# A hybrid transformer layer: the first expert layer's closing work moved into the decay's block and its steps, and the last step by halves of the heads

## The chip, the cores and the metric

The program runs on one core of a Trainium2 chip. The metric is the device time of one execution in microseconds. The kernel before takes 1095.17 us, the median of three runs (1094.95 to 1095.23).

## What is computed

The input x has 2 sequences of 1024 tokens with 128 features. Four parts are added to it in turn, each behind a layer norm:

```
x = x + attn_a(layernorm(x))   # differential attention, 16 heads
x = x + ffn(layernorm(x))      # first expert layer (m1)
x = x + attn_b(layernorm(x))   # the decay: a linear attention, 16 heads of 64
x = x + ffn(layernorm(x))      # second expert layer (m2), same weights
```

In ffn each token goes to the best 2 of 8 experts (silu(x Wg) * (x Wu), then Wd, width 512), and the two outputs are added by their normalised scores. In attn_b, q and k are elu + 1 of projections, a = sigmoid(x Wa + ba + 2) is one decay per token and head, and each head runs S = a S + k v^T, z = a z + k, out = q S / (q z + eps); the heads' outputs go through Wo.

## The kernel before

The tokens are 16 tiles of 128 rows; X holds them all in SBUF. Tiles 0 to 7 are the first sequence, 8 to 15 the second. Each part is a block: a program order of its own for each of the five engines, with semaphores between them, and at its end a border where all engines meet.

**First expert layer (`moe`, tag m1).** Tokens are sorted into 39 slots of 128 rows by an indirect gather, go through their expert (`up`, `gate`, `down`), and are scattered to DRAM. Then `results_in` loads the two results of each token back into `GB`, in quarters of four tiles, SP for the first choice and ScalarE for the second. ScalarE weighs the second (L1387), VectorE weighs the first and adds it to X (L1561) and adds the second (L1567). Because a decay follows, the block goes on: statistics of X (L1544, L1547), standard deviation on ScalarE (L1392), normalised rows XN on ScalarE (L1398; the last quarter on VectorE, L1577), transposes on TensorE (L1310), copies to XNT on ScalarE (L1403), the logits of decay and next router (L1320), and `zz`, `mz`, `LX` (L1582 to L1587). TensorE runs products in between whose results nobody reads (L1300). SP loads the decay's three projection weights at the end (L2282).

**The decay (`decay_attention`).** Ahead of the steps: `mz` through Exp and Ln (L1957, L1959) gives the log decays `la` of all 16 tiles (L2187); a product with a triangle sums them (L1857), a copy gives `L`, its transpose is copied to `LTS` (L2197), stored to DRAM and loaded back row by row, spread over all partitions, as `LQ` (L1680, L1686), one tile a step, two buffers. The first four heads of tile 0 get their rows by a product instead. Then 16 steps, one tile each, written out one after the other. In a step TensorE's order is fixed: four slots of four heads (`across_chunks` L1775 on the state S, `within_chunk` L1784 on weighted scores), and between them the keys, values and queries of the next tile (L1693, L1714), transposes, the state's products (L1804), and the output projection of the tile before (`project_out`, L1749, into the bank SU). ScalarE makes exp of the decays (`exp_decay`, L1934), Relu and Exp for elu, and PSUM copies. POOL masks (L2009), scales keys (`keys_decayed`, L2018) and state (L2028), divides outputs (L2037) and copies a tile of XNT (L2002). VectorE combines (L2108, L2112), weighs scores (L2099), makes elu, updates S (L2129), and chooses the experts of a finished tile. The last step is followed by the last tile's division, two transposes with copies through one bank, and its projection:

```
                step(NT - 1, (NT - 1) % 2, last=True)
                for c in range(2):
                    outputs_turn(NT - 1, c)

                pe.wait_ge(x_added, NT - 1)
                project_out(NT - 1, 2 * NT - 1)
```

**Second expert layer (m2).** The same function. Its POOL begins with a triangle `tri` and `ones` (L1178 to L1181), which TensorE's first counts wait for (L1224). W3 holds the experts' weights for both layers, loaded once during the first attention.

## Time and profile before

| | us |
|---|---|
| median of three runs | 1095.17 |
| the profiled execution | 1094.31 |
| its span | 1092.6 |
| TensorE busy | 980.7 (90%) |
| VectorE busy | 749.6 (69%) |
| ScalarE busy | 747.8 (68%) |
| POOL busy | 437.8 (40%) |
| mean granted clock | 0.954 |

The span runs from the first to the last instruction; times in rows are us from its start. The first expert layer ends and the decay begins at 649, the steps run from 663 to 937, the second expert layer begins at 944. PE is TensorE's products and PEld its weight loads, DVE is VectorE, ACT ScalarE, POOL GpSimd, SP the engine that issues most DMAs. What stands behind `<-` in brackets ended the idle time in front of a row.

### The profile page before, as it was taken

Reading aid. Unit: us, or ns where it says so; the run is one execution under the profiler, and the core shown is the slowest. Engines: PE = TensorE matmul, PEld = TensorE weight load, DVE = VectorE, ACT = ScalarE, POOL = GpSimd, SP = SyncE. Lnnn points to the kernel's source line nnn. Section 1 sums busy time; section 2 is a strip of 40 time slices with the busy share of each in tenths; the row PEclk is TensorE's granted clock in tenths of the full one; section 3 lists DMA queues with packets and bytes.
Section 4 is the critical chain, followed back from the end, with each engine's and each line's share of the span. In section 5 each row is a group of like instructions: output and inputs, shape, how many; then the busy total and the mean of one; then the engine's idle time right before and its main releaser. Section 6 shows DMA issues by size and latency. Waiting matters only on the chain. (4 is left out here: it accounts for less than half of the span.)

```text
span 1092.6 us, 27303 instructions
## 1 busy us (share of the span) xinstructions
PE 980.7 (90%) x10432; PEld 666.1 (61%) x10432; DVE 749.6 (69%) x1513; ACT 747.8 (68%) x1513; POOL 437.8 (40%) x580
## 2 busy tenths in 40 slices
PE   5889999999999999955999988999999999589993
PEld 3333333333333334555999866888787887479993
DVE  7799999999999998885333265676766766523333
ACT  4658888888888887625666477777677776456663
POOL 3752112222112221134766304555555454267651
PEclk9879999999999999986999989999999999679997
DMA  2343111111111110242111223112121120111124
GB/s 74 94 123 105 32 31 32 41 51 32 31 31 32 35 28 2 89 144 62 48 49 48 75 106 112 58 60 79 41 79 49 70 78 2 40 41 50 47 43 128
DMA packets 40038, 64.73 MB, mean 59 GB/s; under 512 B 10024, under 2 KB 21032, under 8 KB 37992
## 3 DMA queue, kind: packets, MB, share of 16 engines
q1 hardware_dynamic: 31736, 50.14, 14.6%
q0 software_dynamic: 4992, 10.23, 3.5%
q10 hardware_dynamic: 3184, 2.63, 0.8%
q8 instruction: 86, 1.41, 0.6%
q14 instruction: 40, 0.33, 0.1%
HBM read 47.86 MB, written 14.68 MB: 57 GB/s over the span
## 5 line engine op out<-in xcount | busy, mean ns | idle before, releaser
L802 ACT ACTIVATE PB<-S 128x512 f32<-128x512 f32 x576 | 307.9, 597 | 71.8 <-PE S L608 67.0
L908 DVE TENSOR_REDUCE mx<-S 128x2 f32<-128x1024 f32 (+1 forms) x192 | 207.6, 1128 | 6.7 <-PE S L594 6.5
L870 POOL TENSOR_SCALAR_AFFINE_SELECT PB<-PB 128x512 f32<-128x512 f32 x128 | 79.1, 636 | 307.3 <-ACT PB L802 307.2
L643 PE MATMUL PV<-PB,VP 128*32 128x256 f32 (+2 forms) x2432 | 177.7, 379 | 0.0
L1526 DVE TENSOR_TENSOR m_hs<-m_gs,m_UP 128x512 f32<-128x512 f32 x78 | 53.7, 688 | 159.4 <-ACT m_gs L1362 157.3
L608 PE MATMUL S<-W 50*128 50x512 bf16 (+3 forms) x768 | 124.1, 329 | 4.9 <-ACT PB L802 4.2
L594 PE MATMUL S<-W 48*128 48x512 bf16 (+3 forms) x640 | 94.5, 326 | 13.1 <-DVE mx L904 4.9
L1202 POOL DMA_INDIRECT yd_rows<-m_ys,m_target x78 | 76.6, 982 | 60.0 <-DVE m_ys L1533 60.0
L1196 POOL DMA_INDIRECT m_xs<-xn_rows,m_source x78 | 75.8, 972 | 45.4 <-issue 23.2
L643 PEld LDWEIGHTS PV<-PB,VP 128*32 128x32 f32 x2432 | 51.6, 108 | 69.2 <-issue 59.5
L594 PEld LDWEIGHTS S<-W 48*128 48x128 bf16 x640 | 26.8, 94 | 107.2 <-issue 44.2
L1256 PE MATMUL m_GP<-m_xt,m_wgu 128*128 128x128 f32 x624 | 84.8, 280 | 1.8 <-ACT m_xt L1358 1.8
L898 DVE TENSOR_REDUCE mx<-S 128x8 f32<-128x1024 f32 x64 | 78.3, 1223 | 11.1 <-PE S L587 10.0
L1358 ACT ACTIVATE m_xt<-m_XT 128x128 f32<-128x128 f32 x78 | 21.7, 278 | 91.5 <-PE m_XT L1247 91.5
L1256 PE MATMUL m_UP<-m_xt,m_wgu 128*128 128x128 f32 x624 | 84.1, 279 | 0.0
L1265 PE MATMUL m_YP<-W,m_hs 128*128 x624 | 82.6, 275 | 1.2 <-DVE m_ys L1533 1.2
L1368 ACT ACTIVATE m_wgu<-W 128x1024 f32 x78 | 82.6, 1058 | 1.4 <-issue 1.3
L1256 PEld LDWEIGHTS m_GP<-m_xt,m_wgu 128*128 128x128 f32 x624 | 77.8, 196 | 3.1 <-issue 3.1
L1934 ACT ACTIVATE d_DM<-d_LQ,d_nL 128x128 f32<-128x128 f32 x252 | 78.1, 387 | 0.0
L1256 PEld LDWEIGHTS m_UP<-m_xt,m_wgu 128*128 128x128 f32 x624 | 77.7, 196 | 0.0
L1265 PEld LDWEIGHTS m_YP<-W,m_hs 128*128 128x128 f32 x624 | 75.8, 192 | 1.6 <-issue 1.6
L1901 ACT ACTIVATE d_enegs<-d_PA 128x512 f32<-128x512 f32 x64 | 37.8, 591 | 47.7 <-PE d_PA L1693 43.3
(315 smaller groups left out, 1902.7 us busy)
## 6 DMA issues: line engine op xcount, KB each, us to landing
d_LQ<-l_rows SPq DMA_DIRECT2D x15, 1024.0 KB, 5.0
W<-qk_parts SPq DMA_DIRECT2D x210, 32.0 KB
qk_parts<-OT SPq DMA_DIRECT2D x24, 256.0 KB, 3.0
W<-qk_parts SPq DMA_DIRECT2D x30, 96.0 KB
W<-in_L_ffn_w_gate SPq DMA_DIRECT2D x1, 2048.0 KB, 9.6
W<-in_L_ffn_w_up SPq DMA_DIRECT2D x1, 2048.0 KB, 14.6
xn_rows<-m_XN SPq DMA_DIRECT2D x8, 256.0 KB, 2.3
m_GB<-yd_rows SPq DMA_DIRECT2D x8, 256.0 KB, 6.4
```

The source lines that it names most:

```text
L594: ins = nc.tensor.matmul(S1[:, b, a, 256 * k:256 * k + w], QS[base:base + KR, s, h, qb * P:(qb + 1) * P], KS[base:base + KR, s, h, c * 512 ...
L608: ins = nc.tensor.matmul(S2[:, j % 3, col:end], KS[base:base + KM, s, h, kb * P:(kb + 1) * P], QS[base:base + KM, s, h, q0:q0 + end - col] ...
L643: ins = nc.tensor.matmul(PV[32 * u:32 * u + 32, shift + col:shift + end], VP[:, g, kb, u // 2, :], PB[:, slot, col:end], start=(kb == 0 an ...
L802: nc.scalar.activation(PB[:, j % NPB, :], S2[:, j % 3, :], ACT.Exp, scale=SC).then_inc(exp_done, 1)
L870: nc.gpsimd.affine_select(out=tri, in_=tri, compare_op=ALU.is_ge, fill=0.0, base=0, pattern=[[0, U], [1, P]], channel_multiplier=-1).then_ ...
L898: nc.vector.reduce_max(mx[:, g % 2, 2].rearrange("p a h q -> p (a h) q")[:, :, q:q + 2], S1[:, b].rearrange("p a (h j k) -> p (a h) j k", ...
L908: nc.vector.reduce_max(mx[:, g % 2, c, :, heads[0], qb], S1[:, b, :, 0:w], AX.X)\
L1202: pool.indirect_dma_start(out=YD[:, :], out_offset=bass.IndirectOffsetOnAxis(ap=target[:, s:s + 1], axis=0), in_=ys[:, s % YB], in_offset= ...
L1256: last = nc.tensor.matmul(H[:, s % 2, j * P:(j + 1) * P], wgu[:, s % 2, k, j * P:(j + 1) * P], xt[:, s % 2], start=True, stop=True)
L1265: last = nc.tensor.matmul(YP[:, 0:P], hs[:, s % 2, j * P:(j + 1) * P], WD[:, bass.ds(e, 1), j, :].rearrange("p o d -> p (o d)"), start=(j ...
L1368: nc.scalar.activation(wgu[:, s % 2], W3[:, 0:2 * n].rearrange("p (k e f) -> p k e f", k=2, e=E) [:, :, bass.ds(e, 1), :].rearrange("p k o ...
L1934: last = nc.scalar.activation(DM[:, i, j % 2, j // 2], LQ[:, b, h], ACT.Exp, bias=nL[:, t, h:h + 1])
```

## The change

It has three parts.

1. **The first expert layer ends early.** Its block ends when the loads of the results are issued. Weighing, adding, statistics, normalising, transposing and the decays are done in the decay's block, for the first sequence (quarters 0 and 1) ahead of the steps and for the second (quarters 2 and 3) inside steps 0 to 7. XN is made by POOL now. GB and XN lie in the place of the gate and up weights in W3, which are loaded again in steps 10 to 13. The decay's projection weights are loaded with Wo, ahead of the results. The first values are copied by VectorE and not by ScalarE; `Ln` adds the one itself.
2. **The last step by halves of the heads.** In step 15 the state is not updated any more; VectorE divides eight heads at a time, each half is turned into its own bank and copied to its own buffer, and the two half projections add up in a bank of PA.
3. **`tri` and `ones` are made once**, by POOL in the first attention, for both expert layers.

```diff
+                    nc.gpsimd.memset(route["ones"][:], 1.0).then_inc(tri_step, 1)
+                    nc.gpsimd.memset(route["tri"][:], 1.0).then_inc(tri_step, 1)
+                    pool.wait_ge(tri_step, 2)
+                    nc.gpsimd.affine_select(out=route["tri"][:], in_=route["tri"][:], compare_op=ALU.is_gt, fill=0.0, base=0,
+                                            pattern=[[1, P]], channel_multiplier=-1).then_inc(tri_step, 1)
...
-                sp.wait_ge(gathered[NQ - 1][0], 16)
-                prefetch(sp)
...
+        TRF = TR[:].rearrange("p j n -> p (j n)")
+        ROWS_TURNED = (AT[:, 0], AT[:, 1], TRF, TRF)
+        ZP, LP, LTP = (OX[:], TRF), (SU[:], TRF), (AT[:, 0], TRF)
+        LTOT = [bank[:, CPS * H:2 * CPS * H] for bank in LP]
+        LAST_TURNED = (TR[:].rearrange("p j n -> p (j n)"), PA[:, 1])
+        LAST_OUT, LAST_YTS = PA[:, 0], KT[:, NT % 2]
...
+                def store_rows(h):
+                    sp.wait_ge(lt_copied, h + 1)
+                    sp.dma_start(LR.rearrange("(g t) h n -> (t h) g n", g=2)[:, h], LTS[:, h]).then_inc(lt_stored, 16)
+                    sp.wait_ge(lt_stored, 16 * (h + 1))
+
+                store_rows(0)
                 for t in range(NT):
                     if t >= 2:
                         sp.wait_ge(expd_done, (t - 1) * 4)
+                    if t == CPS:
+                        store_rows(1)
+                    if t in (10, 11, 12, 13):
+                        sp.wait_ge(rows_turned, NQ)
+                        front["load_again"](sp, t - 10)
...
+                def rows_turn(q):
+                    for j in range(TQ):
+                        pe.wait_ge(rows_ready, TQ * q + j + 1)
+                        last = nc.tensor.transpose(ROWS_TURNED[q][:, j * P:(j + 1) * P], XN[:, TQ * q + j, :], ident[:])
+                    last.then_inc(rows_turned, 1)
+
+                def decay_logits(q):
+                    pe.wait_ge(turned_copied, q + 1)
+                    for t in range(TQ * q, TQ * q + TQ):
+                        col = t % CPS * HE
+                        last = nc.tensor.matmul(ZP[q // 2][:, col:col + HE], XNT[:, t * P:(t + 1) * P], WAX[:],
+                                                start=True, stop=True)
+                    if q % 2:
+                        last.then_inc(z_done, 1)
+
+                def decays_summed(h):
+                    pe.wait_ge(la_ready, h + 1)
+                    laf = la[:, half(h)].rearrange("p t h -> p (t h)")
+                    nc.tensor.matmul(LP[h][:, 0:CPS * H], triu[:], laf, start=True, stop=True)
+                    nc.tensor.matmul(LTOT[h], ones[:], laf, start=True, stop=True).then_inc(l_done, 1)
+
+                def rows_of_decays(h):
+                    pe.wait_ge(l_ready, h + 1)
+                    nc.tensor.transpose(LTP[h][:, 0:P], L[:, half(h)].rearrange("p t h -> p (t h)"), ident[:])\
+                      .then_inc(lt_done, 1)
+
+                def second_half(t):
+                    pe.wait_ge(kt_copied, (t + 1) * 2 + 2)
+                    if t == 2:
+                        rows_turn(2)
+                    elif t == 3:
+                        rows_turn(3)
+                    elif t == 4:
+                        decay_logits(2)
+                        decay_logits(3)
+                    elif t == 5:
+                        decays_summed(1)
+                    else:
+                        rows_of_decays(1)
+
+                TR_TAKEN = {2: (turned_copied, 3), 3: (turned_copied, 4), 4: (z_taken, 2), 5: (e_ready, 8), 6: (lt_copied, 2)}
...
+                def last_turn(c):
+                    pe.wait_ge(last_yn, c + 1)
+                    if c == 0:
+                        pe.wait_ge(yt_copied, 2 * NT - 2)
+                    for j in range(4):
+                        hp = 4 * c + j
+                        last = nc.tensor.transpose(LAST_TURNED[c][:, j * P:(j + 1) * P], YN[:, hp * P:(hp + 1) * P], ident[:])
+                    last.then_inc(last_turned, 1)
+
+                def last_project(c):
+                    pe.wait_ge(last_copied, c + 1)
+                    for hp in range(4 * c, 4 * c + 4):
+                        ins = nc.tensor.matmul(LAST_OUT[:, 0:D + E], LAST_YTS[:, hp], WOX[:, hp], start=(hp == 0), stop=(hp == HP - 1))
+                    if c == 1:
+                        ins.then_inc(last_out, 1)
...
                     if i == 1:
-                        state(t, b, 0)
+                        if not last:
+                            state(t, b, 0)
...
+                    if last:
+                        last_turn(0)
                     if not first:
-                        project_out(t - 1, t * 2 + 1)
+                        project_out(t - 1, t * 2 + (0 if last else 1))
+                    if 2 <= t <= 6:
+                        second_half(t)
...
+                unread_products(12)
+                pe.wait_ge(weighted, TQ)
+                unread_products(20)
+                rows_turn(0)
+                unread_products(6)
+                decay_logits(0)
                 pe.wait_ge(w_loaded, 16 * 3)
                 keys(0, 0)
+                first_values_of(0)
+                rows_turn(1)
+                keys_turn(0, 0, 0)
+                decay_logits(1)
+                keys_turn(0, 0, 1)
+                for c in range(2):
+                    pe.wait_ge(elu_done, c + 1)
+                    first_queries(c)
+                pe.wait_ge(kt_copied, 2)
+                first_values_of(1)
                 pe.wait_ge(const_d, 5)
-                pe.wait_ge(la_ready, 1)
-                laf = la[:].rearrange("p t h -> p (t h)")
-                nc.tensor.matmul(LP[:, 0:NT * H], triu[:], laf, start=True, stop=True).then_inc(l_done, 1)
                 pe.wait_ge(lab_ready, 1)
+                pe.wait_ge(turned_copied, 2)
                 for h in range(HG):
                     last = nc.tensor.matmul(LR0[:, h * P:(h + 1) * P], laB[:, h], triu[:], start=True, stop=True)
                 last.then_inc(rows_done, 1)
-                pe.wait_ge(l_ready, 1)
-                for g in range(2):
-                    last = nc.tensor.transpose(LTP[:, g * P:(g + 1) * P],
-                                               L[:, 8 * g:8 * g + 8].rearrange("p t h -> p (t h)"), ident[:])
-                last.then_inc(lt_done, 1)
-                first_values_of(0)
-                for c in range(2):
-                    keys_turn(0, 0, c)
-                    first_queries(c)
-                nc.tensor.matmul(TP[:, 0:NT * H], ones[:], laf, start=True, stop=True).then_inc(l_done, 1)
-                pe.wait_ge(kt_copied, 2)
-                first_values_of(1)
+                pe.wait_ge(v_done, 1)
+                decays_summed(0)
+                rows_of_decays(0)
                 pe.wait_ge(lt_copied, 1)
                 pe.wait_ge(expd_done, 1)
                 scores(0, 0, 0)
-                pe.wait_ge(e_ready, 4)
+                pe.wait_ge(z_taken, 1)
+                pe.wait_ge(v_done, 2)
...
+                def second_half(t):
+                    if t == 0:
+                        weigh_results(2)
+                        weigh_results(3)
+                    elif t == 2:
+                        deviations(2, half(1), 4)
+                    elif t == 3:
+                        turned_copy(2)
+                    elif t == 4:
+                        turned_copy(3)
+                    elif t == 5:
+                        decays(1)
+                    elif t == 6:
+                        factors(1)
+
                 def step(t, b, last=False):
...
                     exp_decay(t, b, 1)
+                    second_half(t)
...
+                nc.scalar.activation(gone[:], ident[:, 0:1], ACT.Sqrt)
+                weigh_results(0)
+                deviations(0, quarter(0), 1)
+                weigh_results(1)
+                turned_copy(0)
+                deviations(1, quarter(1), 2)
+                nc.scalar.activation(gone[:], ident[:, 0:1], ACT.Exp)
                 exp_(0, 0, 0)
                 exp_(0, 1, 1)
+                turned_copy(1)
+                kt_copy(0, 0, 0)
+                kt_copy(0, 0, 1)
+                decays(0)
+                exp_(0, 2, 4, done=4)
+                exp_(0, 3, 5, done=5)
...
+                def rows(q, ready):
+                    pool.wait_ge(scale_ready, ready)
+                    for t in range(TQ * q, TQ * q + TQ):
+                        nc.gpsimd.tensor_scalar(XN[:, t], X[:, t], mv[:, t, 0:1], rstd[:, t:t + 1], ALU.subtract, ALU.mult)\
+                          .then_inc(rows_ready, 1)
...
                     mask(t, 2)
-                    if not last:
+                    if t == 2:
+                        rows(2, 3)
+                    if t == CPS - 1:
+                        pool.wait_ge(cut_ready, 4)
+                    if t < NT - 2:
                         keys_decayed(t + 1, 1 - b)
                     mask(t, 3)
-                    if not last:
+                    if t < NT - 2:
                         state_decayed(t + 1, 0)
+                    if t == 2:
+                        rows(3, 3)
...
+                def last_outputs(t, b, c):
+                    q = slice(8 * c, 8 * c + 8)
+                    dve.wait_ge(comb_done, t * 4 + 2 * c + 2)
+                    if c == 0:
+                        dve.wait_ge(yn_done, t)
+                        dve.wait_ge(yt_done, t * 2)
+                    nc.vector.tensor_scalar_add(rd[:, q], O[:, b, q, DH], EPS).then_inc(rd_step, 1)
+                    dve.wait_ge(rd_step, t + 1 + c)
+                    nc.vector.reciprocal(rd[:, q], rd[:, q]).then_inc(rd_ready, 1)
+                    dve.wait_ge(rd_ready, t + 1 + c)
+                    nc.vector.tensor_tensor(YN[:, c * 512:(c + 1) * 512].rearrange("p (h v) -> p h v", v=DH), O[:, b, q, 0:DH],
+                                            rd[:, q].unsqueeze(2).to_broadcast([P, 8, DH]), ALU.mult).then_inc(last_yn, 1)
...
+                def second_half(t, place):
+                    if (t, place) == (0, 1):
+                        add_results(2)
+                    elif (t, place) == (0, 2):
+                        add_results(3)
+                    elif (t, place) == (1, 0):
+                        row_moments(2)
+                    elif (t, place) == (1, 1):
+                        row_moments(3)
+                    elif (t, place) == (2, 1):
+                        row_scales(half(1), 3)
+                    elif (t, place) == (5, 0):
+                        decay_terms(1)
+                    elif (t, place) == (5, 2):
+                        decays(1)
+                    elif (t, place) == (6, 0):
+                        sums_of_decays(1)
+                    elif (t, place) == (7, 0):
+                        rows_copy(1)
+                        cut(1)
```

The bodies of `add_results`, `row_moments`, `row_scales`, `weigh_results`, `deviations`, `turned_copy` and the decay's terms are those of the lines named above, for a quarter or a half of the tiles. VectorE's order ahead of the steps is: add_results, row_moments and row_scales of quarter 0, then of quarter 1, the first two elu, decay_terms(0), first_values_copy(0), decays(0), the broadcast for the first rows, sums_of_decays(0), elu, rows_copy(0), elu, first_values_copy(1), weigh(0, 0), cut(0). In a step of VectorE, `second_half(t, 0)` stands ahead of `combine(t, b, 0)`, `(t, 1)` behind update, moments and choose and ahead of `combine(t, b, 2)`, `(t, 2)` behind `weigh(n, 0)` and ahead of `add_out(t - 1)`. POOL's order ahead of the steps is: constants, rows of quarter 0, the copy of tile 0, rows of quarter 1, the copy of tile 1, the first mask.

## Rows read from the trace of the kernel before

**Rows 1.** Windows, a step: us; PE, PEld, DVE, ACT, POOL busy; PEclk, DMA, GB/s.

```profile
697.40:715.00 17.60, 17.60 (x226) 14.40 (x224) 11.85 (x30) 12.55 (x30) 9.70 (x14) 1.00 0.18 62
```

**Rows 2.** Timeline, a step: start, us, engine, line, out<-in, forms [idle before <-releaser].

```profile
696.57 0.61 PE L1775 MATMUL d_OX<-d_S,d_QT 128*128 128x130 f32 x4
...
703.75 1.90 POOL L2018 TENSOR_TENSOR d_KS<-d_Kn,d_wk 128x1024 f32<-128x1024 f32 x1
...
707.55 0.19 POOL L2007 TENSOR_TENSOR d_gate<-ident 128x1 f32<-128x1 f32 x1 [1.90 <-ACT d_DM L1934]
...
709.95 0.69 PE L1784 MATMUL d_OI<-d_V,d_WB 128*64 128x65 f32 x16
...
713.61 0.61 PE L1775 MATMUL d_OX<-d_S,d_QT 128*128 128x130 f32 x4
```

**Rows 3.** Timeline, the last step's tail.

```profile
930.98 2.12 PE L1749 MATMUL d_SU<-d_WOX,d_YTS 128*128 128x136 f32 x16
...
932.57 1.90 POOL L2037 TENSOR_TENSOR d_YN<-d_O,d_rd 128x1024 f32<-128x1024 f32 x1 [2.98 <-DVE d_rd L2121]
...
937.26 3.97 PE L1749 MATMUL d_SU<-d_WOX,d_YTS 128*128 128x136 f32 x16 [0.73 <-issue]
```

**Rows 4.** Timeline, the decay's row sums copied, and step 0's second group exponentiated.

```profile
655.18 0.41 DVE L2197 COPY d_LTS<-d_AT 128x256 f32<-128x256 f32 x1
...
662.70 1.28 ACT L1934 ACTIVATE d_DM<-d_LQ,d_nL 128x128 f32<-128x128 f32 x4
```

**Rows 5.** Timeline, around the border between the first expert layer and the decay.

```profile
623.95 3.04 PE L1300 MATMUL m_UP<-ident 128*128 128x128 f32 x26
...
648.03 0.28 DVE L1587 TENSOR_TENSOR route_LX<-m_XT,norm_sd 128x128 f32<-128x128 f32 x1
...
649.40 0.42 ACT L1957 ACTIVATE d_O<-d_mz 128x256 f32<-128x256 f32 x1 [2.15 <-PEq L2289]
...
649.84 1.28 ACT L1959 ACT_TABLE_LOAD   x1
```

**Rows 6.** Timeline, the first quarter's sums and moments.

```profile
628.32 1.14 DVE L1561 SCALAR_TENSOR_TENSOR X<-m_GB,m_wts,X 128x128 f32<-128x128 f32 x4 [6.97 <-DMA m_GB<-yd_rows]
...
628.54 2.53 ACT L1387 ACTIVATE m_GB<-m_GB,m_wts 128x128 f32<-128x128 f32 x8 [0.50 <-DMA m_GB<-yd_rows]
...
629.86 0.69 DVE L1567 TENSOR_TENSOR X<-X,m_GB 128x512 f32<-128x512 f32 x1 [0.40 <-ACT m_GB L1387]
...
630.59 0.87 DVE L1544 BATCH_NORM_STATS2 norm_stats<-X 128x6 f32<-128x128 f32 x4
...
631.49 0.38 DVE L1547 BATCH_NORM_AGGREGATE norm_mv<-norm_stats 128x2 f32<-128x6 f32 x4
```

**Rows 7.** Groups by form, POOL: forms, count | busy us, mean ns | idle.

```profile
L881 POOL TENSOR_TENSOR PB<-VP,rs 128x512 f32<-128x512 f32 x7 | 8.1, 1164 | 14.7 <-DVE rs L997 13.8 <-PE S L673 1.0
...
L2002 POOL COPY d_xc<-d_XNT 128x128 f32<-128x128 f32 x14 | 4.1, 292 | 0.0
...
L198 POOL TENSOR_SCALAR a_centre<-ident 128x128 f32<-128x128 f32 x1 | 0.6, 576 | 0.0
```

**Rows 8.** Timeline, a POOL product beside a VectorE one, in the first attention.

```profile
479.26 1.57 POOL L881 TENSOR_TENSOR PB<-VP,rs 128x512 f32<-128x512 f32 x1 [6.44 <-DVE rs L997]
```

**Rows 9.** DMA issues: out<-in, queue, count, KB each, median us to landing.

```profile
d_LQ<-l_rows SPq DMA_DIRECT2D x1, 768.0 KB, 4.3
```

**Rows 10.** Timeline, step 1's first combination.

```profile
680.79 0.43 DVE L2108 TENSOR_TENSOR d_ox<-d_OX,d_eL 128x260 f32<-128x260 f32 x1 [0.79 <-PE d_OI L1784]
```

**Rows 11.** Timeline, the decay's logits.

```profile
644.94 1.92 PE L1320 MATMUL m_XT<-d_WAX,d_XNT 128*128 128x24 f32 x16
```

**Rows 12.** Timeline, the second expert layer's start.

```profile
944.47 0.20 POOL L1178 MEMSET m_tri<- 128x128 bf16 x1 [9.99 <-POOLq L2293]
...
945.12 0.29 PE L1224 MATMUL m_UP<-route_M,m_ones 128*128 128x128 bf16 x1 [3.89 <-POOL m_tri L1181]
```

**Rows 13.** Windows, two microseconds of the first quarter's sums.

```profile
630.00:632.00 2.00, 2.00 (x11) 2.00 (x11) 1.93 (x10) 1.49 (x6) 0.00 (x0) 0.50 0.99 378
```

389 lines of the change are left out of this document (192 added, 197 removed).

## The prediction

> **What bounds the kernel now.** I read the page's busy line first, then the windows by stage, then the timeline of the three places that the change touches, and the waits last. The chain of waits is of little use here: it reaches back only to the block border at 944.47, since each part is a block and a border releases every engine at once. In the windows [rows 1] a middle step of the decay is plain: TensorE is busy 17.60 of 17.60 us at full clock, and every other engine has slack. A step lasts 713.61 - 696.57 = 17.04 us [rows 2], so any TensorE work put into a step is paid in full, and work on another engine is paid once it exceeds that engine's slack there. Outside the steps nothing is full: the last projection takes 3.97 us where the same one took 2.12 six microseconds earlier [rows 3]. So time can come from the stretch between the first expert layer and step 0 (628 to 663) and from the tail (931 to 945), and it can be lost in steps 0 to 6.
>
> I work against the profiled execution (1094.31 us, span 1092.6); the median of the runs is 1095.17, 0.86 above, and I take my difference from that.
>
> **Front.** Before, all four quarters are summed, normalised and turned ahead of the border, and step 0 exponentiates its second group of heads at 662.70 [rows 4]. After, the border comes when TensorE's last unread product is done, 623.95 + 3.04 = 626.99, and costs what the present one costs, 648.03 + 0.28 to 649.40, 1.09 us [rows 5]: the block opens at 628.1, and as the gathered rows land at 628.3 [rows 6], the border is hidden. New on the path is ScalarE's Sqrt table, loaded behind the border and no longer ahead of it: 1.28 us [rows 5] and a 0.2 us use, to 629.5. From there, each piece priced by its like before:
> - weigh quarter 0, 1.3 (2.53 for eight), to 630.8; VectorE's add 0.69, statistics 0.87, aggregates 0.38 [rows 6], Sqrt and reciprocal some 0.5, to 633.5.
> - POOL normalises four tiles. No row has this two-operand scalar form on POOL. Below it a 128x128 copy, 0.292; of the same shape and kind with one operand, 0.576 [rows 7]; above it, that one stretched as a POOL product was beside a VectorE one, 1.57 for 1.16 us [rows 7, 8], and once more for the second operand: about 1.1. I take 0.576, the nearest (0.53 from one to the next): 2.2 us, to 635.7.
> - transpose, copy, logits 2.1 us, keys 2.0, two Relu/Exp pairs to 641.3, elu to 642.1; the second quarter's logits stand behind keys_turn, which waits for that elu: 643.7. Terms, Exp, Ln with its table, decay: to 647.1. Broadcast 0.43, four rows' products 1.0, sums, transpose, copies: the row sums are in SBUF at 651.0, against 655.59 now [rows 4].
>
> From there a store and a load decide. Before, the store and then the load end 6.2 us behind that copy (the load alone 4.3 [rows 9]), at 661.75, 0.95 before ScalarE is ready for them: hidden. After, ScalarE has its factors at 652 and the same 6.2 us end at 657.2: the load is what is late next, and of the 10 us by which step 0's first product comes earlier only 662.7 - 657.2 = **5.5 us** count.
>
> **Steps 0 and 1.** Quarters 2 and 3 go in here. ScalarE's eight weighings, 2.53, stand behind the late exponentials, but POOL and VectorE reach that point with a lead and cover them. VectorE's own are not covered: behind the first product of step 1 come add_results(3), 1.14 + 0.69, and row_moments(2), 0.87 + 0.38 [rows 6], 3.1 us in a row ahead of combine(1,0), which now waits 0.79 us for TensorE [rows 10]. So combine is 2.3 late; queued behind it are weigh(1,1) and update(0,1), on which TensorE's product and state wait. With some 0.3 of slack there: **-2.0**. Bounds: 0.5 if VectorE finds other gaps, 3.1 with none.
>
> **Steps 2 to 6.** TensorE gets eight transposes (0.9), logits of eight tiles (as in [rows 11]: 16 products, 1.92), two sums (0.5) and a transpose (0.1): **-3.4**, nothing hides it. POOL's rows(2) in step 2 stand between mask(2,2) and the decayed keys, and wait for the reciprocals, which VectorE issues behind update, moments and choose, at 706.0 in this step's times. Behind ScalarE's Sqrt there the Exp table must come back: it lands between Relu and Exp and pushes elu, weigh and update, so 706.9. Then four rows 2.2, keys 1.90 [rows 2], mask 0.75, VectorE's product 0.7 and the handing on: the matmul that stands at 709.95 [rows 2] starts at 712.8. POOL's idle of 1.90 [rows 2] is in that. **-2.9**; at 0.292 a row -1.7, and -0.8 if the table costs nothing besides; at 1.1, -5.2. rows(3) falls into POOL's longest gap. Step 5's Ln and Exp tables take **-0.5** for the same reason, the added waits -0.1.
>
> One rule of the Trainium skill speaks against this. The row first: an Exp ends at 649.82, the load stands at 649.84 and takes 1.28 [rows 5]. "ScalarE: Activation LUTs", What ACT_TABLE_LOAD costs, counts a drain of 1.38 us on top of such a load, 2.66 a switch. By it the three switches that the path gains (Sqrt in front, the reloads in steps 2 and 5) would cost 4.1 us more and the sum would be a loss of 1.7; the 0.02 us ahead of the load show no drain, so I go by the row.
>
> **Tail.** Step 15 drops state(15,0), 0.64 us of TensorE and a 0.3 us wait: its last combine comes 0.9 earlier. Before: reciprocal, POOL's division 1.90 [rows 3], transpose, copy, transpose, copy, and the projection from 937.26 for 3.97 us at the lower clock, to 941.2. After: VectorE divides by halves (1.15 each, the second from 931.5), the first half is turned and copied beside the second, project_out(14) runs in between and leaves TensorE no long gap; the second half is turned at 933.4 behind it, and the two half projections (2.12 at full clock [rows 3]) end at 936.0. **+5.2**; 3.1 without the clock, 0.9 if only the dropped state counts.
> The second expert layer's first product waits for POOL's triangle, 945.12 against 944.47 [rows 12]; the triangle is made early now: **+0.6**. The first layer gains nothing, VectorE is at its statistics then. The reloads of gate and up weights in steps 10 to 13 put 1 MB ahead of a 1 MB row load, whose landing goes from 5 to some 10 us with a step's lead: 0, and at most 5 a step if that lead were gone. The decay's weights, loaded earlier, can hold the last scatter up by 0.8; the Sqrt table hides that.
>
> **Sum.** 5.5 - 2.0 - 3.4 - 2.9 - 0.5 - 0.1 + 5.2 + 0.6 = 2.4: 1091.9 beside the profiled run, **1092.7 us** beside the median.
>
> **Rivals.**
> - *The insertions hide better (B).* POOL's row costs what the copy does, 0.29 [rows 7] (front +0.7, step 2 +2.1 with the reload covered), and half of steps 0 and 1 is found in gaps (+1.0): 3.8 better, 1088.9. For it: VectorE is busy 11.85 of 17.60 us [rows 1]. Against: the 0.576. The Trainium skill's "GPSIMD Engine Reference", Engine selection, puts work with one input tensor there at roughly line rate, which would speak for B; the trace's one-operand row does not show that rate.
> - *The clock eats it (C).* From 626.99 TensorE has nothing for 2 us, and at 630 to 632 the granted clock is 0.50, the lower level [rows 13]. The new front has gaps of 1.5 and 1.2 us and then four spaced transposes. If the clock falls there, logits, keys and values take twice as long, 2.3 us: 1095.0. In the tail it costs 2.1. Against: TensorE does work between those gaps.
> - *POOL's rows become the bound, slower (D).* Place: rows(0) in front, rows(2) and (3) in step 2. At 1.1 us a row the front loses 2.3 more, the step 2.3 for rows(2) and 2.8 since rows(3) then holds up the mask of step 3: 7.4, so 1100.1. It decides from about 0.84 us a row, where eight rows 0.3 longer take the whole gain.
> - *Each table switch drains ScalarE first (E)*: by the operation ahead of the load, 0.42 [rows 5], three times: 1.3, so 1094.0. The row speaks against it.
>
> **How the numbers follow.** Forecast 0.41, its own range 1090.7 to 1094.7; B 0.25; C 0.19; D 0.12; E 0.03. A measurement of this kernel can tell 0.2% (2.2 us) from no change, and the forecast stands just across that: split 0.56 faster, 0.40 same, 0.04 slower. B is faster; C 0.1, 0.75, 0.15; D slower but for a tenth; E the same. Faster 0.23 + 0.25 + 0.02 = 0.50, same 0.16 + 0.14 + 0.01 + 0.03 = 0.34, slower 0.02 + 0.03 + 0.11 = 0.16. Range 1087.0 to 1098.0: two below B, and the near part of D above.
>
> **What would show it.** Step 0's second group of exponentials at 657, ScalarE idle for the load; combine(1,0) 2 us late; step 2 near 20.3 us and step 4 near 19.0 for 17.04; a POOL row near 0.58; the last projection at 2.1 us in two halves; the second layer's first count right behind its border. I am wrong if step 2 stays under 18 us, if the keys in front run at a clock of 0.5, or if step 0's exponentials don't wait for the load.

## The result and the profile after

The changed kernel takes 1111.85 us (median of seven runs, 1108.8 to 1115.8) where the kernel before took 1095.46 beside it: ratio 1.0151, 95% interval 1.0132 to 1.0169. It is slower by 1.5%, and I had forecast 1092.7 with a range to 1098.0. The profiled execution took 1108.56 (span 1106.7), 14.25 more than that of before. It is shorter than every timed run, and the medians lie 16.4 apart; the account below is of the 14 us that the profile shows.

TensorE's busy time went from 980.7 to 983.4 us only, but the sum over the span hides the place. From the waiting exponentials to step 15 TensorE is busy 262.3 us for 254.0 and stands still 13.3 for 2.7 (windows). The loss is in standstills and in products at the lower clock there, and the step lengths say where. All from the timelines; the first line runs from the issue of the first layer's last scatter to the exponentials that wait for the row sums, the second from there to step 1:

| us | before | after | exp. 3 | exp. 4 | exp. 5 | exp. 9 |
|---|---|---|---|---|---|---|
| last scatter to exponentials | 41.1 | 41.5 | 41.6 | 41.8 | 41.5 | 38.4 |
| exponentials to step 1 | 16.1 | 16.4 | 17.4 | 16.1 | 16.4 | 14.8 |
| step 1 | 17.8 | 21.9 | 19.5 | 17.8 | 21.8 | 17.8 |
| step 2 | 17.0 | 24.3 | 21.6 | 22.8 | 17.7 | 17.8 |
| steps 3 and 4 | 34.1 | 36.3 | 36.6 | 36.3 | 36.3 | 36.3 |
| steps 5 and 6 | 34.5 | 39.6 | 38.0 | 35.1 | 39.5 | 35.1 |

Steps 7 to 14 are as long as before. At step 7 the changed kernel is 19.6 us late; from step 15 on it gets 5.5 back. So the second half inside the steps costs 18.9 (0.4 in step 0, 18.5 in steps 1 to 6), the front gains nothing (it is 0.7 late, 0.3 of it since the last scatter is issued later), and the tail gives nearly what was forecast.

The front of the changed kernel, timeline (start, us, engine, line, out<-in, forms [idle before <-releaser]); it answers [rows 4, 5]:

```profile
621.93 0.97 POOL L1197 DMA_INDIRECT yd_rows<-m_ys,m_target  x1 [0.78 <-DVE m_ys L1458]
...
627.81 1.75 SPq L1154 DMA_DIRECT2D W<-yd_rows  x4
...
629.68 0.22 ACT L1360 ACTIVATE d_WOX<-m_UP 128x64 f32<-128x64 f32 x1 [6.52 <-issue]
631.85 1.28 ACT L1997 ACT_TABLE_LOAD   x1 [1.94 <-PEq L2452]
...
637.21 3.34 POOL L2041 TENSOR_SCALAR W<-X,norm_mv,d_rstd 128x128 f32<-128x128 f32 x4 [3.50 <-DVE d_rstd L2234]
...
642.53 1.96 PE L1611 MATMUL d_PA<-d_WK,d_xc 128*128 128x512 f32 x4
...
655.42 0.32 SPq L1591 DMA_DIRECT2D l_rows<-d_LTS  x1
...
663.42 1.28 ACT L1926 ACTIVATE d_DM<-d_LQ,d_nL 128x128 f32<-128x128 f32 x4 [6.67 <-DMA d_LQ<-l_rows]
```

The loads of the results are issued 5.88 us behind the last scatter (2.36 before), the block opens at 631.85 for the 628.1 of the forecast, four rows on GpSimd take 3.34, and the row sums are stored at 655.42 as they were before [rows 4]. ScalarE then stands for 6.67 us for their load.

Steps 1, 2 and 5, the same view; it answers [rows 2, 10]:

```profile
673.02 1.28 DVE L2214 SCALAR_TENSOR_TENSOR X<-W,m_wts,X 128x128 f32<-128x128 f32 x4
...
680.33 2.97 DVE L2214 SCALAR_TENSOR_TENSOR X<-W,m_wts,X 128x128 f32<-128x128 f32 x4
680.69 1.94 POOL L2077 TENSOR_TENSOR d_YN<-d_O,d_rd 128x1024 f32<-128x1024 f32 x1
...
686.12 0.71 PE L1753 MATMUL d_OX<-d_S,d_QT 128*128 128x130 f32 x4 [2.59 <-DVE d_O L2159]
...
712.59 3.13 POOL L2041 TENSOR_SCALAR W<-X,norm_mv,d_rstd 128x128 f32<-128x128 f32 x4 [2.38 <-DVE d_rstd L2234]
...
719.10 1.13 PE L1762 MATMUL d_OI<-d_V,d_WB 128*64 128x65 f32 x16 [3.73 <-DVE d_WB L2146]
...
722.17 3.57 PE L1727 MATMUL d_SU<-d_WOX,d_YTS 128*128 128x136 f32 x16
...
780.41 1.90 POOL L2077 TENSOR_TENSOR d_YN<-d_O,d_rd 128x1024 f32<-128x1024 f32 x1
780.50 1.96 DVE L2249 SCALAR_TENSOR_TENSOR d_la<-d_zz,d_lz 128x128 f32<-128x128 f32 x1
...
782.61 0.46 PE L1669 MATMUL d_TR<-d_la,d_triu 128*128 128x128 f32 x2 [2.74 <-DVE d_la L2249]
```

Read each group by its brackets. VectorE's four additions take 1.28 us in step 0 and 2.97 in step 1, beside GpSimd's division, and TensorE waits 2.59 for the combination behind them. In step 2 GpSimd waits 2.38 for the reciprocals, makes four rows in 3.13, and TensorE waits 3.73; the projection behind the wait takes 3.57 for 2.12 [rows 3]. In step 5 one small VectorE operation takes 1.96, again beside the division, and TensorE waits 2.74. The granted clock (windows: us; busy time of PE, PEld, DVE, ACT, POOL; PEclk, the share of full speed; DMA, GB/s) behind step 1's and step 2's waits:

```profile
688.70:690.70 2.00, 2.00 (x18) 1.77 (x17) 0.82 (x3) 0.00 (x0) 2.00 (x3) 0.50 0.04 8
720.20:725.20 5.00, 5.00 (x31) 4.78 (x30) 2.02 (x6) 0.00 (x0) 5.00 (x9) 0.50 0.00 0
```

0.50 is the lower of the two levels, 1.2 for 2.4 GHz. The tail and the second layer's start, timeline; they answer [rows 3, 12]:

```profile
950.57 3.63 PE L1727 MATMUL d_SU<-d_WOX,d_YTS 128*128 128x136 f32 x16
...
951.24 0.69 DVE L2180 TENSOR_TENSOR d_YN<-d_O,d_rd 128x512 f32<-128x512 f32 x1
...
954.47 2.04 PE L1719 MATMUL d_PA<-d_WOX,d_KT 128*128 128x136 f32 x16
...
959.93 0.22 PE L1219 MATMUL m_UP<-route_M,route_ones 128*128 128x128 bf16 x1 [3.41 <-PEq L2456]
```

The last projection is at full clock in two halves (2.04 for 3.97), while the one ahead of it now runs at the lower clock for most of its time (3.63, at a granted clock of 0.55); the first count stands right behind the border and no longer behind GpSimd's triangle.

### The profile page after: what moved, and what is told of

Read it like the earlier page. It is cut to its first block and busy times, and to the rows that moved or that the text cites. A ratio compares the mean times of both kernels' runs of the same rounds, so it can differ in the third digit from the quotient of the medians.

```text
span 1106.7 us, 27254 instructions
## 1 busy us (share of the span) xinstructions
PE 983.4 (89%) x10394; PEld 670.3 (61%) x10394; DVE 754.1 (68%) x1515; ACT 747.8 (68%) x1508; POOL 444.5 (40%) x589
## 5 line engine op out<-in xcount | busy, mean ns | idle before, releaser
L595 PE MATMUL S<-W 48*128 48x512 bf16 (+3 forms) x640 | 94.5, 326 | 13.3 <-DVE mx L911 4.9
L595 PEld LDWEIGHTS S<-W 48*128 48x128 bf16 x640 | 26.8, 94 | 107.4 <-issue 44.2
L609 PEld LDWEIGHTS S<-W 50*128 50x128 bf16 x768 | 48.8, 95 | 32.5 <-ACT PB L803 15.9
```

The source lines that it names most:

```text
L595: ins = nc.tensor.matmul(S1[:, b, a, 256 * k:256 * k + w], QS[base:base + KR, s, h, qb * P:(qb + 1) * P], KS[base:base + KR, s, h, c * 512 ...
L609: ins = nc.tensor.matmul(S2[:, j % 3, col:end], KS[base:base + KM, s, h, kb * P:(kb + 1) * P], QS[base:base + KM, s, h, q0:q0 + end - col] ...
```

## The experiments

The kernel before took 1095.5 to 1098.4 us (medians) in the four sets of runs, and its front differs between executions while its steps do not: with the front unchanged, step 0 began 41.1 us behind the last scatter in its own profile, 43.0 and 42.7 in those of experiments 1 and 8. So I compare ratios within a set, read them across sets to 0.3% at best, and take what is smaller from step lengths.

**1. The tail alone.** The kernel before with the last step by halves and the early triangle:

```
-                outputs_turn(NT - 1, c) ... project_out(NT - 1, 2 * NT - 1)
+                last_turn(1); last_project(0); last_project(1)      (and the rest of that part)
-        ones, tri = (sb(k, [P, P], BF16) for k in ("ones", "tri"))
+        ones, tri = route["ones"], route["tri"]
```

> The kernel before with only the last step by halves of the heads and the early triangle; front and steps 0 to 14 as before. Theory 1 (the tail's gain stands by itself): the trace of the changed kernel puts VectorE's first count of the second expert layer 22.1 us behind the start of step 15, against 27.3 before, and what follows gains 0.3 more; so 5.5 us less than before, about 1090. Rival (the tail only gained since the reloaded gate and up weights or the shifted front changed what stands around it): the dropped state and the triangle alone, 1.5 us less, about 1094.

Measured: 1091.76, ratio 0.9953 (0.9935 to 0.9972). The tail's gain stands by itself. Its timeline:

```profile
933.10 2.02 PE L1770 MATMUL d_SU<-d_WOX,d_YTS 128*128 128x136 f32 x16
...
935.39 2.04 PE L1762 MATMUL d_PA<-d_WOX,d_KT 128*128 128x136 f32 x16
...
940.75 0.27 PE L1226 MATMUL m_UP<-route_M,route_ones 128*128 128x128 bf16 x1 [3.31 <-PEq L2340]
```

Both projections are at full clock here; the last one ends 15.9 us behind the start of step 15, for 21.9 before and 17.5 in the changed kernel.

**2. Weights later.**

```
-            for w, name in ((WK[:], "Wk"), ...): sp.dma_start(w, d[name])       (ahead of the results)
+                sp.wait_ge(gathered[NQ - 1][0], 16); front["load_decay"](sp)    (head of the decay's block)
```

> The changed kernel, but the three decay weights (1.5 MB) are issued behind the last landed result, at the head of the decay's block, and no longer ahead of the last scatter. Theory 1 (the weights' packets hold up the last scatter's): the result loads are issued about 2.4 us behind the last scatter, at 624 to 624.5 for 627.8, the block opens near 628.1 and everything behind is 3.8 us earlier: 1108 for 1111.9. Rival (the scatter's landing was late for another reason, or the weights then collide with the results or come late for the keys): loads still near 627.8 or the keys wait; no change within 1 us, 1112.

Measured: 1110.86, ratio 1.0112 (1.0076 to 1.0147).

```profile
623.37 0.97 POOL L1197 DMA_INDIRECT yd_rows<-m_ys,m_target  x1 [0.78 <-DVE m_ys L1458]
...
625.74 2.27 SPq L1154 DMA_DIRECT2D W<-yd_rows  x4
...
631.71 0.20 POOL L1577 MEMSET d_ones<- 128x128 f32 x1 [7.38 <-POOLq L2456]
631.72 1.28 ACT L1999 ACT_TABLE_LOAD   x1 [3.46 <-PEq L2456]
...
644.21 3.70 PE L1613 MATMUL d_PA<-d_WK,d_xc 128*128 128x512 f32 x4
...
664.96 1.28 ACT L1928 ACTIVATE d_DM<-d_LQ,d_nL 128x128 f32<-128x128 f32 x4 [5.10 <-DMA d_LQ<-l_rows]
```

The first half of theory 1 holds: the result loads stand 2.37 behind the scatter again, so the weights had held it up by 3.5. The second half fails in this execution: the block opens 8.35 behind the scatter, 1.6 earlier and not 3.8, and then the keys run at the lower clock (3.70 for 1.96); the exponentials are at 41.6, where they were. The ratio cannot tell whether other executions kept more of it.

**3. Unread products in the waits.**

```
+                    if (t, i) == (0, 1): keep_busy(20)
+                    if (t, i) == (2, 3): pe.wait_ge(kt_copied, 8); keep_busy(20)    (and 14 in steps 1 and 5)
                     pe.wait_ge(w_done, t * 4 + (i + 1))
```

> The changed kernel, with unread 128x128 products on TensorE in its four long waits: 20 ahead of step 0's second group of weighed products, 14 ahead of step 1's second products with the state, 20 ahead of step 2's last group, 14 ahead of step 5's sums (0.13 us each at full clock, less than the wait each time). No wait gets shorter. Theory 1 (a standstill of 2.6 us and more brings TensorE's clock to the lower level, and the time behind it is a loss of its own): the matmuls behind the waits run at full clock, step 0 shorter by up to 1.6, step 1 by 1.5, step 2 by 2.5, step 6 by 1.5: 5 to 7 us less, 1105 to 1107. Rival (the slow matmuls behind the waits have another cause, or are covered by other engines that are late anyway): same step lengths, 1112.

Measured: 1105.79, ratio 1.0084 (1.0048 to 1.0120).

```profile
715.65 2.40 PE L1763 MATMUL d_TR<-ident 128*128 128x128 f32 x20
719.36 0.69 PE L1775 MATMUL d_OI<-d_V,d_WB 128*64 128x65 f32 x16 [1.31 <-DVE d_WB L2159]
...
721.14 2.12 PE L1728 MATMUL d_SU<-d_WOX,d_YTS 128*128 128x136 f32 x16
```

The window behind that wait (columns as above):

```profile
720.00:725.00 5.00, 4.67 (x60) 4.35 (x60) 2.75 (x8) 0.60 (x1) 5.00 (x10) 1.00 0.01 3
```

The wait in step 2 is as long as it was (715.65 to 719.36), but what follows runs at full clock (1.00 for 0.50), the projection in 2.12. Step 1 is 2.4 shorter, step 2 2.7, steps 5 and 6 1.6: theory 1, with 6.7 us for the clock. It was not all free: steps 3 and 4 take 0.4 longer, and in step 0 nothing was gained: from the exponentials to step 1 it took 0.9 longer.

**4. Additions in the load's wait, decays away from the division.**

```
-                    exp_decay(0, b, 1); second_half(0)                (ScalarE's weighing behind the exponentials)
+                    second_half(0); exp_decay(0, b, 1)                (and ahead of them)
-                    (0, 1): add_results(2)   (0, 2): add_results(3)   (1, 0): row_moments(2)   (5, 2): decays(1)
+                    behind combine(0, 0): add_results(2), add_results(3)   (0, 2): row_moments(2)   (5, 1): decays(1)
```

> The changed kernel; ScalarE weighs quarters 2 and 3 ahead of step 0's second group of exponentials (where it stands still for the load of the row sums) and not behind it; VectorE adds quarters 2 and 3 behind step 0's first combine (where it stands still 4.8 us), makes the moments of quarter 2 at the end of step 0 and of quarter 3 inside step 1 as now; the second half's decays are put inside step 5, away from GpSimd's division. Theory 1 (VectorE's operations with two operands in SBUF stand still while GpSimd's division runs: 2.97 for 1.28 us in step 1, 1.96 for 0.3 in step 5; and the weighing delays step 0): step 0 about 20.0 for 22.4, step 1 about 18.3 for 21.9, steps 5 and 6 together 35.2 for 39.6; 10 us less in sum, 1102. Rival (these additions are slow by themselves, or the steps wait for something else, as the row load): the four additions at the new place take 3 us a quarter as well, step 0 as long as now, step 1 at most 1.5 shorter; 1108 to 1112.

Measured: 1102.18, ratio 1.0047 (1.0026 to 1.0068).

```profile
663.35 2.31 DVE L2217 SCALAR_TENSOR_TENSOR X<-W,m_wts,X 128x128 f32<-128x128 f32 x4
...
666.37 1.13 DVE L2217 SCALAR_TENSOR_TENSOR X<-W,m_wts,X 128x128 f32<-128x128 f32 x4
...
769.53 0.29 DVE L2252 SCALAR_TENSOR_TENSOR d_la<-d_zz,d_lz 128x128 f32<-128x128 f32 x1
```

Step 1 is as before the change (17.8), steps 5 and 6 take 35.1: the additions and the small operation were slow by their place, since away from GpSimd's work they take 1.13 and 0.29 (2.97 and 1.96 before); the first four, still beside GpSimd's keys, take 2.31. For step 0 I was wrong: the weighing is gone from ScalarE's path, and from the exponentials to step 1 it is 0.3 shorter only, since VectorE now adds until 0.5 us after the mask is ready. That the time still meets theory 1's 1102 is partly luck: step 2, which it did not name, is 1.5 shorter (22.8 for 24.3), about what step 0 failed to give.

**5. Rows later.**

```
                     mask(t, 2)
-                    if t == 2: rows(2, 3)
...
                         state_decayed(t + 1, 0)
-                    if t == 2: rows(3, 3)
+                    if 2 <= t <= 3: rows(t, 3)
```

> The changed kernel; GpSimd normalises quarter 2 behind the decayed state of step 2 and quarter 3 at the same place of step 3, and no longer ahead of the decayed keys of step 2 and at its end. Theory 1 (step 2's loss is the wait of GpSimd for the reciprocals, four rows of 0.80 us ahead of the decayed keys, 3.7 us together, and the lower clock behind it): step 2 goes from 24.3 to about 17.9 (17.05, four transposes 0.45, 0.4 for the mask of step 3), step 3 to about 17.9; 6 us less in sum, 1106. Rival (the square root's table and the Exp table behind it hold up ScalarE and so the step, whatever GpSimd does): step 2 stays above 20, 1109 to 1112.

Measured: 1104.44, ratio 1.0056 (1.0037 to 1.0075). Step 2 takes 17.7, step 3 17.5: the whole loss of step 2 but its four transposes is gone, with the same two tables on ScalarE. They cost nothing that can be seen:

```profile
703.94 1.28 ACT L1937 ACT_TABLE_LOAD   x1
...
707.44 1.28 ACT L1895 ACT_TABLE_LOAD   x1
```

**6. Another front.**

```
+                    sp.wait_ge(xt_done, 12); follow["load_decay"](sp)     (middle of the experts' part)
-                    unread_products(26)
+                    unread_products(12)
-                unread_products(12) ... unread_products(20)
+                unread_products(20) ... unread_products(26)                (and 4 behind each of three rows)
```

> The changed kernel with another front: the decay weights are loaded in the middle of the experts' part (behind the twelfth of 39 tiles), 12 unread products and not 26 stand ahead of the first layer's border, and 20, 26 and three times 4 unread products (for 12, 20 and none) keep TensorE busy until the first logits. Steps 1 to 15 as now. All by the distance from the issue of the last scatter, where four kernels with the change so far begin the exponentials that wait for the row sums 41.5 to 41.8 us behind it, and the kernel before 41.1. Theory 1 (three things ate the front's gain: results held up 3.4 by the weights, a border of 2 to 3 us for 1.1, keys at the lower clock 1.7): result loads 2.4 behind the scatter, block open at about 7, row sums stored at 31, exponentials at 37.5; 4 us less, 1108. Rival (the border waits for something of the loads themselves, as with the later weights, and the clock falls anyway): block open at 8.3 or later, exponentials at 40 to 41.5, at most 1.5 us less.

Measured: 1106.65, ratio 1.0077 (1.0057 to 1.0098).

```profile
624.46 0.97 POOL L1199 DMA_INDIRECT yd_rows<-m_ys,m_target  x1 [0.78 <-DVE m_ys L1460]
...
626.83 1.75 SPq L1154 DMA_DIRECT2D W<-yd_rows  x4
...
632.81 1.28 ACT L2002 ACT_TABLE_LOAD   x1 [3.89 <-PEq L2459]
...
643.74 1.96 PE L1613 MATMUL d_PA<-d_WK,d_xc 128*128 128x512 f32 x4
...
663.93 1.28 ACT L1931 ACTIVATE d_DM<-d_LQ,d_nL 128x128 f32<-128x128 f32 x4 [6.00 <-DMA d_LQ<-l_rows]
```

Between the two: the keys are at full clock and the exponentials at 39.5, so 2 us are gained where theory 1 had 4. The block again opens 8.35 behind the scatter, as the rival had it, though TensorE has had nothing to do for 3.8 us then.

**7. All mended.** Experiments 4, 5 and 6 together, with 20 unread products in step 0.

> The changed kernel with the other front, the additions of quarters 2 and 3 in step 0's wait for the load, the second half's decays away from GpSimd's division, the later rows, and 20 unread products in step 0's wait. Theory 1 (the losses are these places and nothing else): exponentials 37.5 us behind the last scatter, step 0 about 20, step 1 17.8, steps 2 and 3 17.9 each, step 4 18.8, 5 and 6 together 35.1, all later ones as before; 1091 to 1093, which is not below the kernel before with the tail alone (0.995). Rival (a mended place brings the next one up, as the row load or ScalarE): one of the steps 1 to 6 again 1.5 us or more above these, or the exponentials at 40 and later; 1096 to 1100.

Measured: 1095.01, ratio 0.9968 (0.9952 to 0.9984), between theory 1 and the rival. Steps 1 to 6 are as theory 1 has them, or up to 0.4 us shorter. The exponentials are at 38.9 for its 37.5, and from there to step 1 it takes 17.8: VectorE adds quarters 2 and 3 until 1.9 us past the mask.

**8. The tail alone, with unread products** (8 and 4) in step 15's last two waits.

> The kernel before with the last step by halves and the early triangle, and with 8 and 4 unread products on TensorE in the waits of 1.06 and 0.59 us ahead of step 15's last group. Theory 1 (those gaps are what lets TensorE's clock fall under the last projections but one in part of the executions: 3.63 us for 2.12 in the changed kernel's trace): the projection of step 14 takes 2.0 to 2.1 us in every profile, the mean over runs 0.5 to 1.5 us below that of the tail alone, ratio about 0.994. Rival (clock in the tail is not set by these gaps, or the products hold up the combine's group): no difference to the tail alone or 0.5 longer, ratio 0.995 to 0.996.

Measured: 1091.12, ratio 0.9944 (0.9926 to 0.9962), beside 0.9953 in experiment 1: the difference is within both intervals. The projection of step 14 takes 2.02, but it did in experiment 1 as well.

**9 and 10. Quarter 3 added behind step 0's update**, otherwise experiment 7; and the same with the products of experiment 8.

```
-                        add_results(2); add_results(3)            (behind combine(0, 0))
+                        add_results(2)                            (there)
+                    elif (t, place) == (0, 1): add_results(3)
```

> All of the mended places, but VectorE adds quarter 3 behind step 0's state update and no longer ahead of its second weighing. Theory 1 (step 0 was long in the mended kernel, 17.8 us from its waiting exponentials to step 1 for 16.1 before, because two additions beside GpSimd's keys took 5 us ahead of that weighing, 1.9 us past the mask): 16.1 to 16.8, so 1 to 1.5 us less than the mended kernel, ratio 0.9955, equal to the tail alone. Rival (quarter 3 at the later place holds up the third combine instead): 17.5 or more, ratio 0.997.

> The same with the unread products in step 15. Theory 1: 0.5 to 1.5 us below the kernel with the split alone, about 0.9945. Rival: equal to it.

Measured: 1090.60, ratio 0.9940 (0.9920 to 0.9961), and 1089.18, ratio 0.9924 (0.9904 to 0.9945). Experiment 9, the waiting exponentials and the start of step 1:

```profile
661.88 1.28 ACT L1944 ACTIVATE d_DM<-d_LQ,d_nL 128x128 f32<-128x128 f32 x4 [1.86 <-DMA d_LQ<-l_rows]
...
676.65 0.64 PE L1762 MATMUL d_OX<-d_S,d_QT 128*128 128x130 f32 x4
```

14.8 us, 1.3 less than before the change and below theory 1's 16.1 to 16.8. In the profile of 9 the projection of step 14 takes 3.05, in that of 10 2.02, and the last one ends 17.3 and 15.9 behind the start of step 15: theory 1 for the products, though the intervals of the two overlap. The other profiles bear it out: with the last step by halves and without these products the projection takes 2.95 to 3.63 in seven of nine profiles and 2.02 in two, with them 2.02 in all four. Experiment 10 has the lowest median, 0.8% below the kernel before: the change, with its losses taken out and its tail kept busy. Experiment 8, the tail alone with the same products, has 0.9944, and the two intervals overlap. From the last scatter to step 7 the profile of 10 takes 160.1 us, those with the front unchanged 160.6 (before), 162.5 and 162.1 (experiments 1 and 8). So the first part of the change, even mended, is worth 0.5 to 2.4 us in these profiles, and its times do not show a gain of it.

**11 and 12. What the border waits for.** Experiment 10 with one more operation on GpSimd behind the last scatter, and with four more on VectorE:

```
                     scatter(s)
+                if follow is not None: nc.gpsimd.iota(lane_no[:], [[1, P], [0, PI]], ...)
...
                 y_copy(SLOTS - 1)
+                for c in range(4): nc.vector.tensor_tensor(place_oh[:, c], lane_no[:], placeb[:, c]..., ALU.is_equal)
```

> The fastest kernel so far (split additions, products in step 15) with one more operation on GpSimd behind the last scatter of the first expert layer, an unread count of 128x1024, 1.6 us. In six kernels without the weights' hold-up the decay's block opened 8.35 us behind the issue of the last scatter, and only GpSimd's and VectorE's last instructions stand at a constant distance from it. Theory 1 (what GpSimd does at the end of its part, 7.4 us, sets the border): the block opens 9.9 to 10.0 behind the scatter. Rival a (GpSimd waits there for its scatters to be done, and the count hides behind that): 8.35. Rival b (VectorE, or the result loads, set it): 8.35.

> The same fastest kernel with four more operations on VectorE behind its last copy for a scatter (unread comparisons of 128x1024, 0.68 us each, 2.7 us), GpSimd as it was. Theory 1 (GpSimd sets the border): 8.35 as without them, since VectorE's part ended 1.1 us ahead of the border elsewhere. Rival b (VectorE's end sets it): about 11.0.

Measured in one run each: 1091.90 and 1089.98. The timeline of the one with more on GpSimd, then of the one with more on VectorE:

```profile
624.62 0.97 POOL L1199 DMA_INDIRECT yd_rows<-m_ys,m_target  x1 [0.78 <-DVE m_ys L1463]
625.61 1.96 POOL L1215 IOTA m_lane_no<- 128x1024 bf16 x1
635.24 0.20 POOL L1582 MEMSET d_ones<- 128x128 f32 x1 [7.68 <-POOLq L2483]
```

```profile
623.36 2.48 DVE L1469 TENSOR_TENSOR m_place_oh<-m_lane_no,m_placeb 128x1024 bf16<-128x1024 bf16 x4
623.72 1.17 POOL L1199 DMA_INDIRECT yd_rows<-m_ys,m_target  x1 [0.78 <-DVE m_ys L1460]
632.27 0.20 POOL L1583 MEMSET d_ones<- 128x128 f32 x1 [7.38 <-POOLq L2484]
```

With 1.96 us more on GpSimd the block opens 10.3 behind the scatter (ScalarE's first row of it stands at 634.94), 7.37 behind the count's end. With 2.48 more on VectorE it opens 8.55 behind, as the scatter's own operation takes 0.2 longer, and GpSimd's idle is 7.38 as in experiments 2, 6, 7, 9 and 10. So the end of GpSimd's part takes 7.4 us and sets this border. What GpSimd does in that time no row shows.

## Why the prediction was wrong

By its own steps. (Its sum gives 1092.8, 0.1 above what it wrote.) The profiled execution is 16.7 us above the forecast: 6.2 in the front, 2.4 in steps 0 and 1, 3.9 in step 2, 4.0 in steps 5 and 6, the rest in small terms. What failed is that the forecast let a wait cost its own length only and put the lower clock behind the waits of the steps at nothing (6.7 by experiment 3), took VectorE's operations at the length they have alone, and took the front's border from the wrong engine.

- **Front: +5.5 forecast, -0.7 measured.** The step that failed first is "the decay's weights, loaded earlier, can hold the last scatter up by 0.8; the Sqrt table hides that". They hold it up by 3.5 (experiment 2), and the Sqrt table, which is loaded behind the border, hides nothing of it: the result loads, ScalarE's copy behind them and the border 1.94 behind that copy all come later. The block opens 9.9 behind the scatter, 3.4 later than forecast. The runs show the two transfers in each other's way: the scatter has landed 2.37 behind its issue without the weights and 5.88 with them, and the last weight, issued at 618.55, lands 9.3 us later, when the scatter does. The Trainium skill's "DMA: Bandwidth & Descriptors", Queues, rings and completion order, says that a DMA engine takes turns between the queues that it has work for. The runs agree in that the scatter on GpSimd's queue and the weights on SP's share the engines; how the turns fell no run shows. Second, the border: I let TensorE's last product set it and took 1.09 from [rows 5], a border that GpSimd had reached 26.8 us earlier (timeline of the kernel before):

```profile
649.40 0.62 POOL L2058 COPY d_xc<-d_XNT 128x128 f32<-128x128 f32 x2 [26.82 <-POOLq L2289]
```

  Here GpSimd comes straight from a scatter and needs 7.38, so the block could not have opened before 630.3, weights or not; of the 3.4 the weights cost 1.6 (experiment 2) and this border the rest. Third, the rows: 3.34 and a short handing on for 2.2, 1.2 us. The forecast's chain inside the block was otherwise right to 0.2 us up to the rows (reciprocals 5.25 behind the opening for 5.4), and the row load was what ended it, as forecast; in this execution the load alone took 6.4 where 4.3 stood in [rows 9]. In the other profiles with the change it took 4.1 to 5.8. The scatter's 0.3, the opening's 3.4, the rows' 1.2 and 1.8 more from store to landing, less 0.6 gained on the way, are the 6.2 between forecast and measurement.
- **Steps 0 and 1: -2.0 forecast, -4.4 measured.** That the combination of step 1 would be late behind additions and moments was right, and two terms were missing. The additions take 1.7 longer beside GpSimd's division, so that the combination comes 5.4 us into the step for 2.0 [rows 10]; TensorE had more slack behind it than the 0.3 I gave it, and by experiment 3 the waits cost 1.7 in step 1. The rest of that step's 4.1, 2.4, is the lower clock behind them. On the first, the runs show that the place decides: 1.96 us for 0.29 while the 1.90 of the division runs, and 0.29 away from it (experiment 4). The Trainium skill's "SBUF — State Buffer", Who interferes with whom, says that a VectorE instruction with two SBUF inputs contends with a GpSimd instruction that reads SBUF, and calls the port pair that they share an exclusive lock. The trace agrees with that; that it is the port and nothing else no run here isolates. I had weighed such a stretch for GpSimd [rows 8] and not for VectorE.
- **Step 2: -2.9 and the transposes forecast, -7.25 measured.** The chain was the forecast one link by link, but dearer: the rows began 10.9 us into the step for 10.3 and took 3.13 for 2.2, and TensorE waited 3.73. What was not in the sum at all is the clock behind the wait, 2.7 by experiment 3. I had priced the lower clock in the front and the tail and nowhere else.
- **TensorE's own -3.4** is right to 0.1: steps 2 to 6 of experiment 9, where no wait is left, take 89.1 for 85.6.
- **Step 5: -0.5 for its tables forecast, -5.1 with step 6 measured** (0.6 of it TensorE's sums and transpose). The tables cost nothing: experiment 4 leaves them in place and loses 0.6 in the two steps. The loss was the wait of 2.74 behind the decay's one operation beside the division, and the clock, 1.6 by experiment 3.
- **Tail and second layer: +5.8 forecast, +5.5 measured.** Of these 4.3 stand at the end of the last projection, for 5.2 forecast: the lower clock took 1.5 from the projection of step 14 (3.63 for 2.12), which the sum had at full clock. The first count stands 0.5 closer behind that end, for 0.6 forecast, and the remaining 0.7 came later, where the sum had nothing. In experiment 1, where that projection is at full clock, VectorE takes up the second layer's counts 20.7 us behind the start of step 15 for 27.3 before and 22.1 in the changed kernel. The reloads in steps 10 to 13 cost nothing, as forecast.

Of the rivals, D had the sign, and its point of decision, 0.84 us a row, was nearly reached (0.81 measured); but the dearer rows are 2 of the 14 us, so D is not what happened either. B's row at 0.29 did not come. C's condition, keys of the front at half clock, did not hold in the changed kernel's profile (1.96). It held in those of experiments 2 to 5 (3.61 to 3.70), three of which have the front unchanged: there the row sums are stored 35.1 to 35.5 us behind the scatter for 33.5, and a shorter row load makes up for it. The drain of E showed nowhere: the loads take 1.28, and experiment 5 has two of them in a step of 17.7 us. The Trainium skill's "ScalarE: Activation LUTs", What ACT_TABLE_LOAD costs, counts a drain on top of a load; this case's traces do not agree. None of the three signs by which I would have called myself wrong appeared in the changed kernel's profile: none of them looked at the border, at VectorE beside GpSimd or at the clock inside the steps.

What stays open: what GpSimd does in its 7.4 us; why the row load took from 4.1 to 6.4 us; which part of experiment 2's and 6's gain in the median lies in fronts that their profiles didn't catch; and the 2 us by which the changed kernel's median is further off than its profile, for which there is no trace.

## What to carry to other kernels

A wait put into a full TensorE pipeline cost twice here, its own length and then the lower clock behind it (6.7 us behind three waits of 9 in sum), and unread products in the wait took the second part away. Before work is put into another engine's gaps, look at what runs beside that gap on VectorE and GpSimd, and lay operations with two SBUF operands away from GpSimd's. A border's price here was that of the engine that set it (1.09 us where VectorE ended last, 1.94 behind ScalarE's copy, 7.38 behind GpSimd's scatter), so take it from a border that the same engine set.

## What the runs showed of the hardware

- GpSimd normalises a 128x128 tile with two per-partition operands in 0.81 us (groups by line, GpSimd, changed kernel: forms, count | busy us, mean ns | idle):

```profile
L2041 POOL TENSOR_SCALAR W<-X,norm_mv,d_rstd 128x128 f32<-128x128 f32 x16 | 12.7, 807 | 6.0 <-DVE d_rstd L2234 5.9
```

- Where GpSimd's part with scatters sets the border, the next block opens 7.4 us behind its last operation (7.38 in experiments 2, 6, 7, 9, 10 and 12; 7.37 in experiment 11, where GpSimd's own first operation follows 0.3 later).
- Where ScalarE's copy set it, the block opened 1.93 to 1.94 us behind the copy (changed kernel, experiments 3 to 5).
- Three loads of 1.5 MB in all, queued ahead of a scatter, put its landing off from 2.4 to 5.9 us (experiment 2, changed kernel).
- A VectorE operation of 0.29 us (experiment 4) took 1.96 beside a GpSimd product of 1.90 (changed kernel).
